# An index bound on the gathers of three sparse passes

**Profiler page.** How to read it: one execution, slowest core, us unless ns; L and a number is a source line. 1 busy time by engine, 2 the same in 40 slices (tenths; PEclk the granted TensorE clock), 3 DMA queues, 4 the chain that set the end, 5 groups by cost and what they waited for, 6 DMA issues and landing times. The chain is left out here.

```text
span 6034.9 us, 101940 instructions
## 1 busy us (share of the span) xinstructions
PE 4518.8 (75%) x24450; PEld 3160.4 (52%) x24451; DVE 2977.6 (49%) x7602; ACT 2474.6 (41%) x6473; POOL 3427.6 (57%) x3558
## 2 busy tenths in 40 slices
PE   5477777767777776777767649999867777777899
PEld 4244444534344433333434539999845555555566
DVE  7444444444444443333333623333268888888434
ACT  0544444433434343334343325444454444443221
POOL 0477777777777776777777342222147776674000
PEclk6677777766665665666666569999978888788899
DMA  3677777767677766666666541212244433332101
GB/s 127 192 198 196 198 196 198 196 182 206 199 205 200 206 200 185 192 196 193 194 193 194 156 155 36 37 35 37 43 136 115 114 109 106 106 108 75 59 1 43
DMA packets 551292, 862.46 MB, mean 143 GB/s; under 512 B 211245, under 2 KB 398886, under 8 KB 550982
## 3 DMA queue, kind: packets, MB, share of 16 engines
q0 software_dynamic: 219984, 641.50, 39.2%
q1 hardware_dynamic: 331126, 219.11, 12.0%
HBM read 709.79 MB, written 150.47 MB: 143 GB/s over the span
## 5 line engine op out<-in xcount | busy, mean ns | idle before, releaser
L1025 POOL DMA_INDIRECT rows<-node_limbs,psrc x2496 | 2366.7, 948 | 831.8 <-issue 544.4
L1300 PE MATMUL ps<-rows,hot 128*128 128x257 bf16 x7488 | 1650.0, 366 | 858.6 <-DMA rows<-node_limbs,psrc 706.8
L1089 DVE TENSOR_TENSOR shared<-shared,ps 128x257 f32 x2496 | 1055.8, 423 | 1641.7 <-PE ps L1300 1331.4
L1300 PEld LDWEIGHTS ps<-rows,hot 128*128 128x128 bf16 x7488 | 764.0, 121 | 1679.1 <-DVE shared L1089 835.0
L2228 POOL DMA_INDIRECT rows<-attn_table,psrc x832 | 789.6, 949 | 387.7 <-issue 225.4
L1214 ACT ACTIVATE away<-iota_f,pdl 128x128 f32<-128x128 f32 x2496 | 759.1, 387 | 44.1 <-PE ps L1300 43.9
L2533 PE MATMUL ps<-rows,hot 128*128 128x264 f32 x1664 | 585.7, 503 | 225.8 <-DVE rows L2329 176.9
L2533 PEld LDWEIGHTS ps<-rows,hot 128*128 128x128 f32 x1664 | 374.7, 241 | 354.5 <-issue 175.1
L1871 POOL DMA_INDIRECT resid<-feat,slot_node x106 | 165.7, 1563 | 636.6 <-DVE feat L1886 633.8
L2350 DVE TENSOR_TENSOR sums<-sums,ps 128x264 f32 x832 | 356.7, 429 | 111.5 <-PE ps L2533 44.5
L1988 PEld LDWEIGHTS ps<-feat 128*128 128x128 f32 x3392 | 397.1, 193 | 8.4 <-DVE feat L1915 2.4
(11 more groups left out here) (459 smaller groups left out, 5352.1 us busy)
## 6 DMA issues: line engine op xcount, KB each, us to landing
slot_rows<-blank SPq DMA_DIRECT2D x451, 130.0 KB
rows<-node_limbs,psrc POOLq DMA_INDIRECT x2496, 3.2
feat<-in_edge_attr_dram SPq DMA_DIRECT2D x832, 32.0 KB
node_limbs<-limbs SPq DMA_DIRECT2D x99, 196.0 KB, 4.0
feat<-slot_rows SPq DMA_DIRECT2D x106, 130.0 KB
rows<-attn_table,psrc POOLq DMA_INDIRECT x832
node_limbs<-limbs SPq DMA_DIRECT2D x12, 784.0 KB, 3.6
w<-in_L_ffn_W_dram SPq DMA_DIRECT2D x8, 1024.0 KB, 11.3
```

The source lines that it names most:

```text
L1025: g.indirect_dma_start(rows[:, n % RING, :], None, tables[k % 2], bass.IndirectOffsetOnAxis(ap=psrc[:, n:n + 1], axis=0)).then_inc(row_sem ...
L1089: v.tensor_tensor(row, row, ps[banks(k, i)[h * G + b]][:, 0:F + 1], ALU.add).then_inc(added.h, 1)
L1300: mm = pe.matmul(ps[cycle[s]][:, 0:F + 1], hot[:, 2 * half + h, b, :], rows[:, s, m * LIMB:m * LIMB + F + 1], start=(m == 0), stop=(m == 2))
```

**Timings so far.**

- time, median of 3 runs: 6044.03 us (6043.4 to 6044.16)
- profiled execution, its own time: 6036.78 us
- its span: 6034.9 us
- busy: PE: 4518.8 us (75%)
- busy: DVE: 2977.6 us (49%)
- busy: ACT: 2474.6 us (41%)
- busy: POOL (GpSimd): 3427.6 us (57%)
- software DMA queue (the gathers and scatters of GpSimd): 219984 packets, 641.50 MB

**Task.**

```python
N, E, F = 6250, 100000, 256                 # nodes, edges, features
src = randint(0, N, (E,))                   # source node of each edge
dst = sorted(...)                           # destination nodes, in order; src follows them

def _gcn_conv(h, W, b, src, dst, norm):     # src, dst with a loop of each node added
    h = h @ W
    msg = h[src] * norm[:, None]            # a gather of rows
    out = segment_sum(msg, dst, num_segments=N)
    return out + b

x = x + gcn(layernorm(x))                   # three _gcn_conv, a batch norm behind each
x = x + mixture_of_experts(layernorm(x))
x = x + graph_attention(layernorm(x))       # gathers rows by src once more
x = x + top_k_feed_forward(layernorm(x))
```

**Change tried.** Each gather of the passes is given a bound for its indices. A lane whose index is greater than the bound is not copied, and no error is raised for it. Nothing else is edited; the indices are those of before.

```diff
                             g.indirect_dma_start(rows[:, n % RING, :], None, tables[k % 2],
-                                                 bass.IndirectOffsetOnAxis(ap=psrc[:, n:n + 1], axis=0)).then_inc(row_sem[n % RING].h, 16)
+                                                 bass.IndirectOffsetOnAxis(ap=psrc[:, n:n + 1], axis=0),
+                                                 bounds_check=NPAD - 1, oob_is_err=False).then_inc(row_sem[n % RING].h, 16)
```

**Predicted.** GpSimd was taken to bound the sparse passes: 2496 gathers at 948 ns and about 300 ns make 3,115 us. Nothing removed and, in the likeliest case, nothing added left 6044 us; predicted 6046 us, range 6030 to 6370.

**After the run.** The kernel now needs 2.2% more time.

The kernel with the bound takes 6179.66 us (median of 8 runs, 6176.35 to 6183.07) beside 6044.1 us before (8 runs): a ratio of 1.0224, 95% interval 1.0213 to 1.0235. It is 135.6 us slower. The traces shown are of one execution each, 6036.78 us before and 6180.82 us after, so they lie 144.0 us apart.

The account below looks back on a forecast made before the run.

Parts of the forecast that it names:

- likeliest case: GpSimd's handler for the gathers makes the index test in any case: sum 0, time stays at 6044 us; chance of same 0.45.
- GpSimd sets the pace, and what is added to a gather is paid 2496 times: Three sparse passes: gathers start 1.25 us apart without a break, so 10 ns on each gather are 25 us.
- No lane is beyond the bound, so nothing is saved: Gathers of the passes: sources lie in 0 to 6249, bound 6271, so every gather moves the bytes it moved before.
- The register write hides: GpSimd's sequencer: a register perhaps written for the bound should add nothing, as gathers start after the same 0.30 us.
- The opposite case: GpSimd's handler: test code runs only with a bound, about 50 ns a gather, 125 us, 6169 us; chance of slower 0.47.
- The upper end of the range: Gathers of the passes: a test of about 130 ns, called a fifth of the scatter's 615 ns, would make 6370 us.
- Faster would need a handler that is quicker with the bound or without the error flag: GpSimd's handler for the gathers: a faster kernel needs this, which no row suggests; chance 0.08.

Follow-up runs that it names:

- run 6: Not a label: the words are "by that run" and "6% of them"; that run is the change with a bound of 3124, 6178.46 us, ratio 1.0232.

**Why the forecast's range held, and its likeliest case did not.**

The forecast was 6046 us, in a range of 6030 to 6370.

**The main cause of the 135.6 us is GpSimd's own work on each gather: with a bound it takes 1004 ns instead of 948.** 2496 gathers at 56 ns make 139.8 us; the trace has 139.9 us more busy time on that line, 2.2 us more idle time ahead of it, and 142.0 us more between the first and the last gather. With the bound held in a register written once, so that only the bound on each gather was left of the change, a gather still took 1001 ns and the kernel 1.0220 times as long as before (1.0202 to 1.0237).

- *GpSimd sets the pace, and what is added to a gather is paid 2496 times: right.* The sum by gathers and the time agree within 5 us. The stronger witness is a run whose bound skipped about half of all lanes: 249.6 MB fewer moved, the DMA engines' share of the middle of the passes fell from 0.67 to 0.44, and the time was 1.0232 times that before, as with the change. (Its passes alone, without the zeroing that it needs at their front, took 12.3 us less than the change's 3290.4.) With the change as it stands, TensorE sat idle for landing rows 786.0 us where it was 706.8; the median time from issue to landing did not grow (3.2 us, before and after), the gathers only started later. TensorE's own lower clock (0.64 over the passes, 0.67 before) held nothing up, since no gather waited more than 0.3 us for a matmul in either kernel.
- *No lane is beyond the bound, so nothing is saved: right.* The software queue moved 641.50 MB before and after; skipping half of the lanes took 249.6 MB off it.
- *The register write hides: right.* 2496 moves of 29 ns came in and the gap between gathers stayed 0.30 us; the last move stands 14.1 us ahead of its gather, and writing the register once instead brought nothing outside the intervals. That a gather released by a matmul has the same 0.30 us gap was the reason given for it, and the trace after shows the same.
- *The handler tests the indices in any case, so the bound is free, 6046 us: wrong.* This was called the likeliest case, by a little, though its chance was 0.45 and that of a slower kernel 0.47; the step had no price in any row. The opposite case, code that runs only when a bound is given, at about 50 ns or 125 us, 6169 us, came much nearer: 56 ns was measured, and 6179.66 us. That nearness is luck. The 50 ns were a twelfth of the 615 ns that an accumulating scatter takes beyond a gather, and no row spoke for a twelfth. The upper end of the range was put at 130 ns, called a fifth; a fifth is 123 ns, which makes 6351 us and not 6370. The range held because it was left wide on the slow side. What the handler does in the 56 ns no record shows; that 64 indices pay 37 ns and 128 pay 56 speaks for a part that goes by the index.
- *Faster would need a handler that is quicker with the bound or without the error flag, and no row suggests it: right.* With the bound and the error flag a gather took 1015 ns and the kernel 1.0280 times as long as before (1.0263 to 1.0298). So where there is a bound, leaving the flag out is worth 11 ns, and it does not make up for the 56 that the bound costs.

The Trainium skill, "DMA: Bandwidth & Descriptors", section "SWDGE vs HWDGE vs iDMA", says that a DMA issued from GpSimd has its descriptors computed by code on one of the engine's cores. The trace agrees as far as it goes: an option on the instruction makes GpSimd's own record 56 ns longer, while the queue moves the same 641.50 MB.

There are lanes that a bound could usefully skip: those of edges that belong to another node tile, or to the padding, about 6% (832 pairs of 128 lanes for 100,000 edges). Their indices would have to be set beyond the bound, which wasn't tried. But half of all lanes skipped brought back 12.3 of the 142.0 us in the passes, so by that run 6% of them would not have repaid the bound either, as long as GpSimd sets the pace.

**What to carry to other kernels.**

Find out first whether the bytes or the making of the gather sets the pace. Here the gathers started at an even distance, each after the same short gap, whatever they waited for, and the engine that writes them was the limit. Skipped lanes were then worth next to nothing, and an option of the instruction was paid by the count of gathers (56 ns each, 2.2% of the kernel). Where a row has no price for an option, time one run with it before building on it; and see that a register written for an experiment is read by something: 2496 writes that nothing read left the program at 101940 instructions, as without them.

**What the runs showed of the hardware that was not expected.**

- A gather of 64 rows of 1,568 bytes took GpSimd 900 ns, one of 128 rows 946 ns: between these two sizes the work is nearly all fixed for each instruction.
- A bound cost 37 ns for 64 indices and 56 ns for 128; the error flag on top of it another 10 ns for 128, by medians (1012 against 1002).
- A lane skipped by the bound still moves 4 bytes: packets of three rows (4704 bytes) shrank to 3140, 1576 or 12 bytes by the lanes skipped, and the count of packets stayed at 219984. GpSimd's gather took 999 ns with half of the lanes skipped and 1004 ns with none.
